# A graph network's edge sort writes one list of one-hots fewer, and the build of the counts writes it instead

## What was changed

The sort no longer makes and stores `order.scatter`: the second comparison of each half and its transfer go. The build of the counts makes both of its one-hots in bf16, keeps the narrow ones in two buffers of 16 tiles in place of a ring of four, and GpSimd sends each full buffer to `order.scatter`. VectorE waits for that transfer before it fills the buffer again. The loops of VectorE and TensorE there now hold 32 tiles in place of 4 and 16, and VectorE's first 32 tiles stand ahead of its loop.

```diff
--- before.py
+++ after.py
@@ -535,14 +535,13 @@
         R2 = T // (2 * G2)
         s_tr, s_rows, s_flags, s_back, s_cuts, s_d2 = (
             sem(n) for n in ("s_tr", "s_rows", "s_flags", "s_back", "s_cuts", "s_d2"))
-        s_wide, s_oh, s_w, s_ohs, s_ws = (pair_of(n) for n in ("s_wide", "s_oh", "s_w", "s_ohs", "s_ws"))
+        s_wide, s_oh, s_w = (pair_of(n) for n in ("s_wide", "s_oh", "s_w"))
         rows = sb("rows", [P, B, P], F32)
         first = sb("first", [P, B, P], F32)
         lastf = sb("lastf", [P, B, P], F32)
         tilef = sb("tilef", [1, T], F32)
         fresh = sb("fresh", [1, T], F16)
         ohb = sb("ohb", [P, 2, G2, P], BF16)
-        ohs = sb("ohs", [P, 2, G2, P], BF16)
         with nc.Block() as block:
             @block.vector
             def _(dve):
@@ -574,10 +573,6 @@
                         dve.wait_ge(s_w[h], i * 16 + 16)
                         dve.tensor_scalar(flat(ohb[:, h, :, :]), flat(k.psum[:, 4 * h:4 * h + 4, :]), k.iota_p[:, :],
                                           None, ALU.is_equal).then_inc(s_oh[h], 1)
-                        dve.wait_ge(s_ws[h], i * 16 + 16)
-                        dve.tensor_tensor(ohs[:, h, :, :], over_mid(k.iota[:, :], G2),
-                                          over_last(order.local[:, ds(i * (2 * G2) + h * G2, G2)], P),
-                                          ALU.is_equal).then_inc(s_ohs[h], 1)
 
             @block.tensor
             def _(pe):
@@ -600,7 +595,7 @@
 
             @block.sync
             def _(sp):
-                free(sp, *s_w, *s_ws, by=16)
+                free(sp, *s_w, by=16)
                 sp.wait_ge(s_flags, 1)
                 for b in range(B):
                     sp.dma_start(order.cuts[b * P:b * P + width[b], :], first[0:width[b], b, :]).then_inc(s_cuts, 16)
@@ -609,12 +604,8 @@
                         sp.wait_ge(s_oh[h], i + 2)
                         sp.dma_start(order.gather[:, ds(i * (2 * G2 * P) + h * (G2 * P), G2 * P)],
                                      flat(ohb[:, h, :, :])).then_inc(s_w[h], 16)
-                        sp.wait_ge(s_ohs[h], i + 1)
-                        sp.dma_start(order.scatter[:, ds(i * (2 * G2 * P) + h * (G2 * P), G2 * P)],
-                                     flat(ohs[:, h, :, :])).then_inc(s_ws[h], 16)
                 for h in range(2):
                     sp.wait_ge(s_w[h], R2 * 16 + 16)
-                    sp.wait_ge(s_ws[h], R2 * 16 + 16)
                 sp.wait_ge(s_cuts, B * 16)
 
 
@@ -640,6 +631,7 @@
 
         self.s_got = [ctx.enter_context(nc.semaphore(f"s_got{q}")) for q in range(4)]
         self.got = 0
+        self.s_list = [ctx.enter_context(nc.semaphore(f"s_list{h}")) for h in range(2)]
         self.s_iota = ctx.enter_context(nc.semaphore("s_iota"))
         self.s_const = ctx.enter_context(nc.semaphore("s_const"))
 
@@ -1589,18 +1581,26 @@
 
         wide = sb("wide", [P, NP], F16)
         node = sb("node", [P, T], F32)
-        hot_s = sb("hot_s", [P, RING, NP], F16)
-        hot_d = sb("hot_d", [P, RING, P], F16)
-        zero = sb("zero", [P, 512], F16)
+        hot_s = sb("hot_s", [P, RING, NP], BF16)
+        hot_d = sb("hot_d", [P, 2, BATCH, P], BF16)
+        zero = sb("zero", [P, 512], BF16)
         cum = sb("cum", [P, 3, NP], F32)
         s_wide, s_hot, s_zero, s_tile, s_d = (sem(n) for n in ("s_wide", "s_hot", "s_zero", "s_tile", "s_d"))
         s_cum = [sem(f"s_cum{h}") for h in range(2)]
+        s_list = k.s_list
         s_st = [sem(f"s_st{h}") for h in range(3)]
         with nc.Block() as block:
             @block.gpsimd
             def _(pool):
                 pool.iota(wide[:, :], [[1, NP]], base=-(NP // 2), channel_multiplier=0,
                           allow_small_or_imprecise_dtypes=True).then_inc(s_wide, 1)
+                with pool.Fori(0, T // (2 * BATCH)) as i:
+                    for h in range(2):
+                        pool.wait_ge(s_hot, i * (2 * BATCH) + (h + 1) * BATCH)
+                        pool.dma_start(order.scatter[:, ds(i * (2 * BATCH * P) + h * (BATCH * P), BATCH * P)],
+                                       flat(hot_d[:, h, :, :])).then_inc(s_list[h], 16)
+                for h in range(2):
+                    pool.wait_ge(s_list[h], T // (2 * BATCH) * 16)
 
             @block.vector
             def _(dve):
@@ -1608,12 +1608,20 @@
                 dve.memset(zero[:, :], 0.0).then_inc(s_zero, 1)
                 c.link(dve.tensor_scalar(node[:, :], order.node[:, :], float(-(NP // 2)), None, ALU.add))
                 dve.wait_ge(s_wide, 1)
-                with dve.Fori(0, T // RING) as i:
-                    for q in range(RING):
-                        t = ds(i * RING + q, 1)
-                        dve.wait_ge(s_tile, i * RING + (q + 1))
-                        dve.tensor_scalar(hot_d[:, q, :], k.iota16[:, 0:P], order.local[:, t], None, ALU.is_equal)
-                        dve.tensor_scalar(hot_s[:, q, :], wide[:, :], node[:, t], None, ALU.is_equal).then_inc(s_hot, 1)
+                def compare(i, first):
+                    for h in range(2):
+                        for u in range(BATCH):
+                            t = ds(i * (2 * BATCH) + (h * BATCH + u), 1)
+                            if u == 0 and not first:
+                                dve.wait_ge(s_list[h], i * 16)
+                            dve.wait_ge(s_tile, i * (2 * BATCH) + (h * BATCH + u + 1))
+                            dve.tensor_scalar(hot_d[:, h, u, :], k.iota16[:, 0:P], order.local[:, t], None, ALU.is_equal)
+                            dve.tensor_scalar(hot_s[:, u % RING, :], wide[:, :], node[:, t], None, ALU.is_equal)\
+                                .then_inc(s_hot, 1)
+
+                compare(0, True)
+                with dve.Fori(1, T // (2 * BATCH)) as i:
+                    compare(i, False)
 
             @block.tensor
             def _(pe):
@@ -1621,18 +1629,19 @@
                 pe.wait_ge(s_zero, 1)
                 for b in range(7):
                     pe.matmul(k.psum[:, b, :], zero[:, 0:P], zero[:, :], start=True, stop=False, skip_group_check=True)
-                with pe.Fori(0, T // BATCH) as i:
-                    _, node_tile = nc.values_load_multi_w_load_instructions(
-                        order.tile[0:1, ds(i * BATCH, BATCH)], engines=(mybir.EngineType.PE,), min_val=0, max_val=NT - 1)
-                    for u in range(BATCH):
-                        q = u % RING
-                        pe.wait_ge(s_hot, i * BATCH + (u + 1))
-                        for b, at, n in parts:
-                            if b in (0, 4):
-                                pe.wait_ge(s_cum[b // 4], node_tile[u] + 1)
-                            last = pe.matmul(k.psum[:, b, 0:n], hot_d[:, q, :], hot_s[:, q, at:at + n],
-                                             start=False, stop=False, skip_group_check=True)
-                        last.then_inc(s_tile, 1)
+                with pe.Fori(0, T // (2 * BATCH)) as i:
+                    for h in range(2):
+                        _, node_tile = nc.values_load_multi_w_load_instructions(
+                            order.tile[0:1, ds(i * (2 * BATCH) + h * BATCH, BATCH)], engines=(mybir.EngineType.PE,),
+                            min_val=0, max_val=NT - 1)
+                        for u in range(BATCH):
+                            pe.wait_ge(s_hot, i * (2 * BATCH) + (h * BATCH + u + 1))
+                            for b, at, n in parts:
+                                if b in (0, 4):
+                                    pe.wait_ge(s_cum[b // 4], node_tile[u] + 1)
+                                last = pe.matmul(k.psum[:, b, 0:n], hot_d[:, h, u, :], hot_s[:, u % RING, at:at + n],
+                                                 start=False, stop=False, skip_group_check=True)
+                            last.then_inc(s_tile, 1)
 
             @block.scalar
             def _(act):
```

## The program it belongs to

```python
edge_index = jnp.stack([src, dst])
x = _layernorm(x + _L0_gnn_ref(x, edge_index, node_type_8, edge_type_8, ...))   # graph transformer, 2 layers
x = _layernorm(x + _L1_gnn_ref(x, src, dst, ...))                               # mean over neighbours
x = _layernorm(x + _L2_gnn_ref(x, ..., edge_index))                             # 3 gated rounds
x = _layernorm(x + _L3_gnn_ref(x, edge_index, ...))                             # 2 attention layers
...
agg = jax.ops.segment_sum(alpha[..., None] * m, dst, num_segments=n)            # in the transformer
agg = jax.ops.segment_sum(m[src], dst, num_segments=n_nodes)                    # in the gated rounds
```

## Where the time went without the edit

| What | Before |
|---|---|
| Profiled execution | 5591.19 us, span 5589.3 us |
| Busy over the span | TensorE 3853.0 us, VectorE 3508.0 us, GpSimd 1397.7 us |
| Stage of the lists, 540 to 660 us | VectorE busy 116.06 us of 120, TensorE 55.54 us, granted clock 0.50, DMA 227 GB/s |
| Build of the counts, 700 to 840 us | TensorE busy 123.71 us of 140, VectorE 105.62 us, granted clock 0.95, DMA 12 GB/s |
| Build of the counts, 1260 to 1400 us | TensorE busy 104.92 us of 140, VectorE 78.25 us, granted clock 0.84, DMA 88 GB/s |
| Narrow one-hot of the counts (L1615) | x416, 105.6 us in all, 254 ns each |

### Its profile

One profiled execution on the slowest core, in us unless ns is written; L12 is line 12 of the kernel. 1 busy time (PEld: TensorE's weight loads), 2 busy tenths in 40 slices (PEclk: granted clock), 3 DMA queues, 4 the chain that ended last, 5 costly groups with the idle time before them and its releaser, 6 DMA issues. The chain is left out here.

```text
span 5589.3 us, 80742 instructions
## 1 busy us (share of the span) xinstructions
PE 3853.0 (69%) x20241; PEld 2380.6 (43%) x20242; DVE 3508.0 (63%) x6686; ACT 1409.2 (25%) x3151; POOL 1397.7 (25%) x1357
## 2 busy tenths in 40 slices
PE   2678588877685666658566653885999667774476
PEld 1344343333333655423355542452444345453465
DVE  8987876665434777663477766762101446667798
ACT  2530000111021333211133321330100145553355
POOL 0420000000003777200277730000000077772000
PEclk7975599998896677679778766997999856666677
DMA  0000400112142666303366640984575155553441
GB/s 4 0 0 28 169 12 35 67 73 91 46 189 85 183 182 183 73 8 150 102 181 183 183 95 19 307 264 165 198 288 213 49 170 160 160 160 73 137 121 50
DMA packets 339209, 678.54 MB, mean 121 GB/s; under 512 B 49533, under 2 KB 239998, under 8 KB 316542
## 3 DMA queue, kind: packets, MB, share of 16 engines
q1 hardware_dynamic: 279165, 512.31, 27.0%
q0 software_dynamic: 59904, 164.51, 11.0%
HBM read 509.90 MB, written 166.75 MB: 121 GB/s over the span
## 5 line engine op out<-in xcount | busy, mean ns | idle before, releaser
L1037 POOL DMA_INDIRECT g_e_got<-relation_table,g_e_idx x832 | 808.9, 972 | 1807.4 <-ACT g_e_idx L957 1586.3
L1037 POOL DMA_INDIRECT ga_e_got<-gat_table,ga_e_idx x416 | 468.9, 1127 | 1319.3 <-ACT ga_e_idx L957 1193.2
L1633 PE MATMUL psum<-adj_hot_s,adj_hot_d 128*128 128x512 f16 (+1 forms) x2912 | 625.7, 379 | 136.7 <-issue 85.3
L1137 PE MATMUL psum<-g_e_wtd,g_e_hot 128*128 128x136 f32 x1664 | 519.3, 414 | 96.8 <-DVE g_e_wtd L1295 92.4
L1633 PEld LDWEIGHTS psum<-adj_hot_s,adj_hot_d 128*128 128x128 f16 x2912 | 278.4, 103 | 484.6 <-issue 162.3
L1137 PE MATMUL psum<-ga_e_wtd,ga_e_hot 128*128 128x260 f32 x832 | 392.7, 602 | 114.9 <-DVE ga_e_wtd L1295 114.5
L1616 DVE TENSOR_SCALAR adj_hot_s<-adj_wide,adj_node 128x3200 f16<-128x3200 f16 x416 | 435.5, 1047 | 0.0
L1089 PE MATMUL psum<-g_q,g_e_hot_q 128*128 x2496 | 371.3, 271 | 85.8 <-issue 44.0
L1137 PEld LDWEIGHTS psum<-g_e_wtd,g_e_hot 128*128 128x128 f32 x1664 | 353.4, 266 | 123.9 <-DVE g_acc L1308 64.7
L1887 PE MATMUL psum<-ggn_adj_buf,ggn_M 128*128 128x512 f32 (+1 forms) x1050 | 403.7, 547 | 2.5 <-PEq L653 2.5
L1089 PEld LDWEIGHTS psum<-g_q,g_e_hot_q 128*128 128x128 bf16 x2496 | 277.4, 122 | 138.4 <-issue 90.2
(11 more groups left out here) (480 smaller groups left out, 7164.6 us busy)
## 6 DMA issues: line engine op xcount, KB each, us to landing
ggn_adj_buf<-adjacency_t SPq DMA_DIRECT2D x75, 1600.0 KB, 7.6
relation_table<-g_tab_out SPq DMA_DIRECT2D x50, 1024.0 KB, 3.9
adjacency<-adj_cum SPq DMA_DIRECT2D x25, 1600.0 KB, 5.2
gd_ring<-adjacency_t SPq DMA_DIRECT2D x125, 320.0 KB, 3.0
g_e_hot_q<-by_dst_gather SPq DMA_DIRECT2D x208, 128.0 KB, 3.8
g_e_hot<-by_dst_scatter SPq DMA_DIRECT2D x52, 512.0 KB, 4.2
g_e_hot_p<-by_dst_gather SPq DMA_DIRECT2D x208, 128.0 KB, 2.2
nb_cum<-adjacency SPq DMA_DIRECT2D x25, 1024.0 KB, 12.7
```

The source lines that it names most:

```text
L1037: pool.indirect_dma_start(got[:, q, u, :], None, table[:, :], bass.IndirectOffsetOnAxis(ap=idx[:, q, u:u + 1], axis=0)).then_inc(s_got[q], 16)
L1137: pe.matmul(k.psum[:, SUM_BANK + u, 0:FW], hot[:, b, q * GRP + u, :], wtd[:, q, u, :], start=True, stop=True).then_inc(s_sum[u], 1)
L1633: last = pe.matmul(k.psum[:, b, 0:n], hot_d[:, q, :], hot_s[:, q, at:at + n], start=False, stop=False, skip_group_check=True)
```

## Expected

The prediction took VectorE to bound the list stage, which would then end on the transfer's return, and TensorE the counts. Its terms summed as 5584 - 44 - 5, about 5535 us, with a range of 5510 to 5556 us.

## On the chip

Faster: a run takes 1.2% less time than it did.

The changed kernel takes 5518.04 us (median of four runs, 5515.36 to 5530.15) where the kernel before took 5586.93 us beside it: a ratio of 0.9877, with a 95% interval of 0.9855 to 0.9898, about 69 us less. The forecast was 5535 us within 5510 to 5556 us.

What follows compares the result with a forecast made beforehand.

Steps and rivals of the forecast that it cites:

- The term for the list stage: Sort's list stage: without the second comparison, 26 halves lose 1.7 us each, about 44 us, between 40 and 52.
- The forecast's own second figure: List stage: a half takes 2.5 us, not about 2.8, if transfers land in 2.6 us.
- The narrow one-hots cost nothing where they are kept: Counts: TensorE sets the pace, the wide comparison holds 1047 ns, and GpSimd's issuing of transfers vanishes in VectorE's slack.
- The strongest way to the other side: Counts: bf16 output or GpSimd's descriptors slow the wide comparison past 1.75 us per tile, about 5620 us; chance slower 0.05.
- The loop heads of TensorE: Counts: half as many turns of TensorE's loop return some issue gaps, counted as 5 us, at most 20.
- the sum: Whole kernel: 5584 less 44 for the list stage and 5 for TensorE's loop turns, about 5535 us.

## Review

### Why the prediction was right, and what it missed

**The main cause.** The list stage of the sort lost a comparison of 2.28 us for each of its 26 halves, and VectorE had set its pace. From its first comparison to the first matmul of the next stage it takes 77.7 us where it took 126.0. With this part of the change alone, the counts as they were and a fixed tile stored in place of the list (so that its outputs are not the reference's), the same stretch took 77.8 us and the kernel 5552.08 us against 5592.35, 40 us less. The rewritten counts alone gave 0.9995 of the time before (0.9985 to 1.0005).

**The term for the list stage: right, a little small.** The forecast took 44 us off it, with two buffers that come back every 5.7 us or so. Measured are 48.3 us: a half takes 2.61 us (65.3 us between the first and the last of 26 comparisons) in place of 4.46. The size that was off is the landing of a transfer. The forecast used 3.1 us, the median of the list that is no longer made there, over the whole kernel; in this stage a transfer lands in 2.6 us, with one list as with two. The forecast's own second figure, 2.5 us per half at 2.6 us of landing, was the nearer one. That the stage would come to wait for the transfer's return is right: 15 of 26 comparisons waited for it, and one way round of a buffer, 5.25 us, sets the pace of two halves. The wait itself is small, 7.0 us beside 60.5 us of comparing.

**The narrow one-hots cost nothing where they are kept: right.** The wide comparison takes 1048 ns with bf16 results and 1047 ns with fp16. GpSimd's 26 transfers take it 0.79 us each to issue and land in 3.2 us, and no instruction of VectorE is seen to wait for one. The strongest way to the other side, a wide comparison slowed by the bf16 output or by GpSimd, did not come up. The 1.75 us per tile that it set against TensorE fit the stretch up to 1160 us; over the whole stage a tile took 1.82 us (759.0 us over 416).

**The loop heads of TensorE: right in size.** The forecast counted 5 us for half as many turns of TensorE's loop in the counts. A turn of the loop costs 0.4 us (gaps of 2.86 to 2.90 us with a turn, 2.48 without), 13 turns fewer make 5 us. With the longer loop alone, TensorE's idle time in that stage fell from 133.5 us to 128.6; in the changed kernel it is 125.6. The kernel's time does not show it: with the longer loop alone it was 0.9993 of the time before (0.9983 to 1.0002). The first pair of traces differs by 10.1 us in that stage, 7.9 us of it idle time and 2.2 us busy time, and the busy time scatters by more than that from kernel to kernel (615.0 to 626.8 us at granted clocks of 0.93 to 0.91).

**What the sum lacked: 23 us gained and some 10 given back.** The gain comes from the attention network, where GpSimd's 416 gathers set the pace, 946 ns each, and where a gather that starts just behind a weighing on VectorE (a product of two tensors in SBUF, 1.22 us) takes 1.96 us. In the changed kernel one weighing of each round starts 0.08 us behind its gather, and before it started 0.08 us ahead. The stretch takes 571 and 573 us in two executions of the changed kernel and 594 us before. It belongs neither to the sort's part (594.1 us alone) nor to the counts' part (594.7 us alone), and five idle fills on VectorE in another stage took it away again in the one execution with them (595.5 us, 5546.31 us in all). Issuing that weighing behind the next sum in the kernel before, with no instruction more, brought the stretch to 576.8 us and the kernel to 5570.52 us against 5591.90. Two earlier tries, a fill ahead of the weighing to delay it, gave no gain (1.0003 and 1.0018 of the time before), but there the fill itself started within 0.04 us of the gather. So the order of these two instructions gives at least 17.6 of the 23.5 us by itself, and the change met the better order by accident: this part of the gain is luck. Why five instructions decide on it is open. In the changed kernel a sum on VectorE starts 0.12 us later after the preceding weighing, round after round, and with the five fills it does not; no run tells what delays it.

Given back are some 10 us in the stages outside these three. The four traces with the shorter sort have 4118 to 4123 us there, five of the six with the old sort 4108 to 4114; the sixth, with the reordered weighing, has 4117. In the first pair of traces 6.1 of the 9.7 us lie between the counts and the gathers, and 3.6 us behind the gathers. This is close to the scatter, and no run here tests it. It stays open.

Without the accident the change is worth about 47 us (with the five fills: 5546.31, one execution, against 5593.80), against 49 forecast. That the measured time lies 17 us under the likeliest one is the attention's order, which the profile before showed in its gathers, mean 1127 ns over a median of 946, and which the prediction did not look at since the diff doesn't go there.

### What to carry to other kernels

When a comparison is taken out of a stage with two buffers, price the stage that is left by the whole way round of one buffer (compute, issue, landing), and take the landing from that stage, not from the tensor's median over the kernel. A gain in a stage that the diff doesn't touch is to be tested before it is claimed: rerun, do each half alone, and move the program by a few idle instructions. Where a mean is well above its median, look at what ran beside the long ones; here the cure was to issue one instruction a place later.

### What the runs showed of the hardware that was not expected

A gather on GpSimd that starts 0.08 to 0.10 us behind the start of a VectorE product of two tensors in SBUF ends some 0.82 us behind that product's end (1.94 to 1.96 us in all); one that starts 0.08 us ahead of it takes 0.94 us, and the product takes 1.22 us in either case. The 0.82 us hold for all 83 long gathers of the kernel before, to 0.01 us, wherever in the product they start (0.06 to 0.83 us). The Trainium skill's page "SBUF — State Buffer", section "SBUF: two separate sides", says that VectorE and GpSimd share a pair of SBUF ports as an exclusive lock, that a VectorE operation with two SBUF inputs takes it against a GpSimd operation that reads SBUF, and that whichever starts first has it for the whole instruction while the other blocks. The trace agrees for the gather that comes second, 1.0 us longer, if a gather counts as an operation that reads SBUF. It does not agree for the product that comes second: it isn't lengthened by a gather that started 0.08 us ahead of it.

A fill seems to hold a gather too: a gather that started 0.01 us ahead of a fill of 0.33 us and 0.25 us ahead of the weighing behind that fill took 2.23 us. A delay made of such a fill is therefore no neutral one beside GpSimd.
